# Split-operand scores, taken twice, in three attention layers of a gated transformer kernel

## What was changed

Layer 0 stays as it is. In layers 1 to 3 queries and keys are split into a high and a low fp32r part. Four heads (32 rows) make a group; a group's operands are stacked on contraction rows 0 to 95 (high, low, high of the queries against high, high, low of the keys), by transfers from SBUF to SBUF; rows 96 and 97 carry the mask and rows 98 to 105 the negated maxima of the four heads in two parts against a head indicator. Scores are first taken with queries on partitions (sc), for the maximum alone; this is negated, split, transposed (mx, mT) and moved to rows 98 to 105. Then they are taken again, shifted, with keys on partitions (st), and ScalarE writes the exponential straight from PSUM to PT. A matmul per tile and chunk of 102 or 103 keys (pv) gives the unnormalised values and the sums in 36 columns; VectorE divides (nd). Projections of layers 2 and 3 follow as matmuls of their own (cT, pj). The next unit's sc and mx lie between the steps of a unit.

```diff
+G4 = 4
+GK = G4 * SK
+CK = 103
+PARTS = [(0, 103), (103, 103), (206, 102)]
+STEPS = 2 * len(PARTS)
+MAXES = [(0, 6), (6, 12), (12, 16)]
+SCORES = [[(0, 0, GK, 0), (1, 0, 154, GK)], [(1, 154, GK, 0), (2, 0, GK, 154)], [(3, 0, GK, 0)]]
...
+    def slot(m, before=(), mid=(), late=(), end=(), follows=True):
+        l, u = m // U + 1, m % U
+        st = [[("st", l, u, n)] for n in range(STEPS)]
+        nxt = (m + 1) // U + 1, (m + 1) % U
+        sc = [[("sc", *nxt, i)] if follows else [] for i in range(UT)]
+        mx = [[("mx", *nxt)], [("mT", *nxt)]] if follows else [[], []]
+        nd = cT = pj = norm = xt = []
+        if u or l == NL - 1:
+            p = (m - 1) // U + 1, (m - 1) % U
+            s = 2 * p[0] + 1
+            nd = [("nd", *p)]
+            if p[0] == 1:
+                nd += stats(s, p[1])
             else:
...
+                cT = [("cT", *p)]
+                pj = [("pj", *p)] + stats(s, p[1])
+            norm, xt = [("ln_apply", s, p[1])], [("xt", s, p[1])]
+        if l == 1:
+            norm, xt = norm + xt, []
+        quant = f2 = norm6 = xt6 = q3 = []
+        if 6 <= m < 6 + U:
+            w = m - 6
+            quant, f2, norm6 = [("quant", w)], [("f2", w)] + stats(6, w), [("ln_apply", 6, w)]
+            xt6, q3 = [("xt", 6, w)], [("q", 3, w)]
+        behind = m + 1 >= 8
+        return (list(before) + ([] if behind else sc[0]) + nd + st[0] + st[1] + quant + cT + st[2]
+                + (sc[0] if behind else sc[1]) + list(mid) + st[3] + pj + f2 + st[4] + (sc[1] if behind else [])
+                + mx[0] + st[5] + norm + list(late) + [("pv", l, u, 0)] + mx[1] + xt + norm6 + xt6
+                + [("pv", l, u, 1)] + q3 + list(end))
...
+                elif kind == "kx":
...
+                    sp.wait_ge(k_split, l)
+                    if l >= 2:
+                        sp.wait_ge(k_ready, B * (l - 1))
+                    for g in range(G4):
+                        for r, half in ((0, 0), (32, 0), (64, 1)):
+                            sp.dma_start(kstack[r:r + 32, g, :].bitcast(F32),
+                                         ksplit[32 * g:32 * g + 32, half, :].bitcast(F32)).then_inc(k_in, 16)
...
+                elif kind == "q":
...
+                    if m == 0:
+                        sp.wait_ge(ones_set, 3)
+                    if m >= U:
+                        sp.wait_ge(st_full, STEPS * (m - U + 1))
+                    emptied(sp, item)
+                    for g in range(G4):
+                        for r, src in ((0, q_hi), (32, q_lo), (64, q_hi)):
+                            sp.dma_start(Qs[r:r + 32, u, g, :].bitcast(F32),
+                                         src[32 * g:32 * g + 32, m % 2, :].bitcast(F32)).then_inc(q_in[m % 2], 16)
+                elif kind == "mT":
...
+                    emptied(sp, item)
+                    for g in range(G4):
+                        sp.dma_start(Qs[98:106, u, g, :].bitcast(F32),
+                                     mTs[32 * g:32 * g + 8, m % 2, :].bitcast(F32)).then_inc(max_in[m % 2], 16)
...
+                elif kind == "kE":
+                    _, l, b = item
+                    pool.wait_ge(k_in, 192 * l)
+                    if l >= 2:
+                        pool.wait_ge(st_full, STEPS * (number(l - 1, (b + 1) * U // B - 1) + 1))
+                    pool.tensor_tensor(
+                        Ks[0:96, b, :].rearrange("p (g h k) -> p g h k", g=G4, h=G4),
+                        kstack[0:96, :, b * SK:(b + 1) * SK].bitcast(F32).rearrange("p g (a k) -> p g a k", a=1)
+                        .broadcast_to([96, G4, G4, SK]),
+                        own4[0:96, :].rearrange("p (a h b) -> p a h b", a=1, b=1)
+                        .broadcast_to([96, G4, G4, SK]), ALU.mult).then_inc(k_ready, 1)
...
+                elif kind == "st":
...
+                    if n == 0 and m == 0:
+                        filled(act, ("PV", 0, U - 1))
+                    if n == 0 and m == U + 1:
+                        filled(act, ("back1", U - 1))
+                    if n == 0 and m >= 2:
+                        act.wait_ge(nd_full, m - 1)
+                    act.wait_ge(st_full, STEPS * m + n + 1)
+                    act.activation(PT[0:CK, m % 2, 2 * n:2 * n + 2, :],
+                                   TB[n % 2][0:CK, :].rearrange("p (c n) -> p c n", c=2),
+                                   ACT.Exp).then_inc(pt_ready, 1)
...
+                elif kind == "sc":
...
+                    t = UT * number(l, u) + i
+                    if i == 0 and t:
+                        dve.wait_ge(max_ready, number(l, u))
+                    for c, (h0, h1) in enumerate(MAXES):
+                        dve.wait_ge(scores_full, 3 * (total("S") + t) + c + 1)
+                        dve.tensor_reduce(mxu[:, i, h0:h1], SC[c][:, 0:SK * (h1 - h0)]
+                                          .rearrange("p (h k) -> p h k", k=SK), AX.X, ALU.max
+                                          ).then_inc(scores_taken, 1)
+                elif kind == "mx":
...
+                    dve.wait_ge(scores_taken, 3 * (total("S") + UT * (m + 1)))
+                    if m:
+                        filled(dve, ("mT", (m - 1) // U + 1, (m - 1) % U))
+                    else:
+                        dve.wait_ge(ones_set, 1)
+                    top = mxu[:, :, :].rearrange("p i (g h) -> p i g h", g=G4)
+                    link(dve.tensor_scalar(mxs[:, :, :, 0:4], top, -1.0, None, ALU.mult))
+                    dve.scalar_tensor_tensor(out=mxs[:, :, :, 4:8], in0=top, scalar=-1.0,
+                                             in1=mxs[:, :, :, 0:4].bitcast(F32), op0=ALU.mult,
+                                             op1=ALU.subtract).then_inc(max_ready, 1)
+                elif kind == "nd":
...
+                    dve.wait_ge(nd_full, m + 1)
+                    if m >= U + 1:
+                        filled(dve, ("cT", (m - 1) // U + 1, (m - 1) % U))
+                    sums = SC[3][:, 0:36 * UT * G4].rearrange("p (a n) -> p a n", n=36)
+                    link(dve.reciprocal(rd[:, :, :], sums[:, :, 32:36]))
+                    dve.tensor_tensor(mix[:, :, :, :], sums[:, :, 0:32].rearrange("p a (h d) -> p a h d", d=8),
+                                      rd[:, :, :].rearrange("p a (h d) -> p a h d", d=1)
+                                      .broadcast_to([P, UT * G4, 4, 8]), ALU.mult).then_inc(mix_ready, 1)
+                    dve.wait_ge(mix_ready, m + 1)
+                    if l == 1:
+                        link(update(unit(u), mix[:, :, :, :].rearrange("p a h d -> p (a h d)"), tg[:, l:l + 1]))
+                elif kind == "pj":
...
+                    ps = filled(dve, item)
+                    update(unit(u), ps[:, 0:UQ], tg[:, l:l + 1]).then_inc(evac_dve, 1)
+                    emptied(dve, item)
...
+                elif kind == "sc":
...
+                    t = UT * m + i
+                    if i == 0:
+                        pe.wait_ge(q_in[m % 2], 192 * (m // 2 + 1))
+                        pe.wait_ge(k_ready, B * (l - 1) + b + 1)
+                        pe.wait_ge(mask_in[b], 32 * l)
+                        if m == 0:
+                            pe.wait_ge(ones_set, 3)
+                        if m == U:
+                            pe.wait_ge(g_ready, B * E * FT)
+                    for c, pieces in enumerate(SCORES):
+                        pe.wait_ge(scores_taken, 3 * total("S") + max(0, 3 * (t - 1) + c + 1))
+                        for g, k0, k1, at in pieces:
+                            ins = pe.matmul(SC[c][:, at:at + k1 - k0], Qs[0:98, u, g, i * P:(i + 1) * P],
+                                            Ks[0:98, b, GK * g + k0:GK * g + k1], start=True, stop=True)
+                        ins.then_inc(scores_full, 1)
+                elif kind == "mT":
...
+                    ps = acquire(pe, item)
+                    pe.wait_ge(max_ready, number(l, u) + 1)
+                    for i in range(UT):
+                        ins = pe.transpose(ps[:, i * P:(i + 1) * P],
+                                           mxs[:, i].rearrange("p g n -> p (g n)").bitcast(F32), ident)
+                    ins.then_inc(misc_full, 1)
+                elif kind == "st":
...
+                    k = STEPS * m + n
+                    if n == 0:
+                        pe.wait_ge(max_in[m % 2], 64 * (m // 2 + 1))
+                        if m == 0:
+                            pe.wait_ge(ind_in, 64)
+                            pe.wait_ge(pt_copied, 3 * total("T"))
+                        if m == U:
+                            pe.wait_ge(ytmp_ready, B * E)
+                    if k >= 2:
+                        pe.wait_ge(pt_ready, k - 1)
+                    for r in range(2):
+                        g, (k0, w) = (2 * n + r) // 3, PARTS[(2 * n + r) % 3]
+                        ins = pe.matmul(TB[n % 2][0:w, r * UQ:(r + 1) * UQ],
```

(191 more changed lines are left out.)

295 lines of the change are left out of this document (155 added, 140 removed), and 3 rows, old and new, of the table tiles.

## The program it belongs to

```python
x = x + tanh(g_xattn[l]) * attention_l(layernorm(x), ctx)      # l = 0 .. 3
x = x + tanh(g_ffn[l]) * ffn_l(layernorm(x))
# attention of layers 1 to 3, per batch and head:
scores = (q @ k.T) / sqrt(8)            # q: 512 x 8, k: 77 x 8; plus a mask in layers 1 and 3
p = softmax(scores, axis=-1)
ctx = p @ v                             # layers 2 and 3: ctx @ Wo.T + bo
# ffn: layer 0 a linear in e4m3, layer 1 eight experts (two chosen per row, gated gelu),
#      layer 2 a linear in e4m3, layer 3 eight experts (one chosen per row), layernorm
```

## The kernel as it stood

| | |
|---|---|
| median of 3 runs | 607.95 us |
| the profiled execution's span | 606.5 us |
| TensorE matmuls busy | 495.2 us (82%) |
| TensorE weight loads busy | 341.3 us (56%) |
| VectorE busy | 406.2 us (67%) |
| ScalarE busy | 230.8 us (38%) |
| GpSimd busy | 199.7 us (33%) |
| layer 1's attention, about | 105 to 180 us |
| attentions of layers 2 and 3, about | 372 to 535 us |

### Profiler output for the unedited kernel

One profiled execution on the slowest core, in us unless ns is written; L12 is line 12 of the kernel. 1 busy time (PEld: TensorE's weight loads), 2 busy tenths in 40 slices (PEclk: granted clock), 3 DMA queues, 4 the chain that ended last, 5 costly groups with the idle time before them and its releaser, 6 DMA issues.

```text
span 606.5 us, 6310 instructions
## 1 busy us (share of the span) xinstructions
PE 495.2 (82%) x2060; PEld 341.3 (56%) x2060; DVE 406.2 (67%) x939; ACT 230.8 (38%) x449; POOL 199.7 (33%) x133
## 2 busy tenths in 40 slices
PE   4867678789888999899898995885686678999894
PEld 3545455557666666555564662564554446677572
DVE  3989988977775454362555338787988976743454
ACT  3341554435534343364342432443442345302102
POOL 3215633353432325224242224552143334400001
PEclk9986999979997999899997998997987979899998
DMA  8900000000000000000003000000000000000000
GB/s 324 400 4 0 1 1 1 0 1 1 2 0 1 0 2 0 0 1 18 1 1 138 1 0 1 1 0 2 1 1 0 0 1 1 1 0 1 0 2 35
DMA packets 3055, 14.27 MB, mean 24 GB/s; under 512 B 720, under 2 KB 1104, under 8 KB 2640
## 3 DMA queue, kind: packets, MB, share of 16 engines
q1 hardware_dynamic: 2016, 12.97, 5.4%
q10 hardware_dynamic: 1008, 0.91, 0.5%
HBM read 13.35 MB, written 0.52 MB: 23 GB/s over the span
## 4 chain that ended last, share of the span: by engine, by line
PE 53%; DVE 27%; ACT 10%; issue 6%; POOL 2%; DMA 1%; POOLq 0%; SPq 0%; DVEq 0%; ACTq 0%
PE TB L1362 9%; PE SC L1236 7%; PE MB L1265 5%; DVE mx L954 4%; PE SC L1337 4%; PE SC L1336 4%; PE SC L1335 4%; DVE probs L960 4%; ACT probs L691 3%; PE TB L1252 3%; PE SC L1399 2%; PE SC L1401 2%; PE SC L1400 2%; ACT PT L702 2%; DVE PT L1100 2%
## 5 line engine op out<-in xcount | busy, mean ns | idle before, releaser
L572 POOL TENSOR_TENSOR probs<-probs,rden 128x1232 f32<-128x1232 f32 x32 | 72.3, 2258 | 163.1 <-DVE rden L974 163.1
L1100 DVE SCALAR_TENSOR_TENSOR PT<-SC,col,PT 128x512 f32<-128x512 f32 x64 | 48.0, 749 | 80.7 <-ACT PT L748 61.6
L1236 PE MATMUL SC<-Kp,xnT 128*128 128x385 f32 (+1 forms) x192 | 92.8, 595 | 6.3 <-ACT xnT L685 2.9
L1252 PE MATMUL TB<-sqw,probs 128*128 128x128 f32 x320 | 50.6, 293 | 47.5 <-ACT PT L702 34.8
L691 ACT ACTIVATE probs<-probs 128x770 f32<-128x770 f32 x64 | 42.2, 710 | 99.7 <-DVE probs L960 99.7
L1362 PE MATMUL TB<-PT,w 128*128 128x512 f32 x128 | 69.0, 621 | 10.6 <-DVE PT L1100 10.6
L1265 PE MATMUL MB<-PT,Vp 128*128 128x256 f32 (+1 forms) x320 | 74.8, 391 | 0.0
L1335 PE MATMUL SC<-x_part,w_hi 128*128 128x512 f32 x128 | 73.8, 576 | 0.0
L1252 PEld LDWEIGHTS TB<-sqw,probs 128*128 128x128 f32 x320 | 37.2, 145 | 64.1 <-ACT PT L702 42.4
L748 ACT ACTIVATE PT<-SC,col 128x512 f32<-128x512 f32 x64 | 43.9, 687 | 74.8 <-PE SC L1337 74.8
L1265 PEld LDWEIGHTS MB<-PT,Vp 128*128 128x128 f32 (+1 forms) x320 | 63.4, 199 | 14.4 <-issue 6.0
(11 more groups left out here) (186 smaller groups left out, 768.1 us busy)
## 6 DMA issues: line engine op xcount, KB each, us to landing
w<-w_in SPq DMA_DIRECT2D x1, 4096.0 KB, 15.1
kv<-kv_in SPq DMA_DIRECT2D x4, 512.0 KB, 8.1
w<-w_in SPq DMA_DIRECT2D x1, 2048.0 KB, 19.6
kv<-w_in SPq DMA_DIRECT2D x1, 2048.0 KB, 7.6
sqw<-sqw_in SPq DMA_DIRECT2D x1, 808.0 KB, 12.4
x<-x_in SPq DMA_DIRECT2D x1, 512.0 KB, 3.8
out<-x SPq DMA_DIRECT2D x2, 256.0 KB, 2.0
row<-row_in ACTq DMA_DIRECT2D x1, 378.5 KB, 6.8
```

Source lines behind the costliest of these rows:

```text
L572: pool.tensor_tensor(pv, pv, rden[:, k % 3, :].rearrange("p (h a) -> p h a", a=1) .broadcast_to([P, H, SK]), ALU.mult).then_inc(probs_read ...
L1100: dve.scalar_tensor_tensor(out=gg[:, j % 2, :], in0=SC[2 * (j % 2)][:, :], scalar=col[:, bass.ds(e * 2 * FT + (COL["b1"][0] + j), 1)], in1 ...
L1236: ins = pe.matmul(dst, q, Kp[l % 2][:, u * B // U, SK * h0:SK * h1], start=True, stop=not masked)
L1252: ins = pe.transpose(TB[n % 2][0:m, P * (c - c0):P * (c - c0) + P], probs[:, k % 3, k0:k0 + m], ident)
```

## Timing with the edit

The edit cost 13.7% of the run time.

The changed kernel takes 691.82 us, the median of 3 runs (689.39 to 693.8), against 607.95 us: ratio 1.137, with a 95% interval of 1.132 to 1.142. It is 84 us slower where 35 us faster were forecast. The profiled execution's span is 690.0 us.

The account below looks back on a forecast made before the run. TensorE was taken to bound units at about 17 us: 33 us saved over twelve, plus about 6 us for structures not built, minus about 4 us exposed, 35 us off; 573 us, between 548 and 600 us 8 times in 10.

Parts of the forecast that it names:

- VectorE carries most of the time in the attentions, and its relief is 4.3 us a unit: Layers 1 to 3: VectorE loses 6.3 us per 256 queries, gains 2 us of small operations; 52 us over 12 units.
- The rounding steps of layer 2: Layer 2's 2265 ns rounding step seems to wait behind GpSimd's normalisation; removing that may free 2 to 3 us in four units.
- TensorE sets a unit at about 17 us: Attentions of layers 1 to 3: TensorE bounds each unit of 256 queries at about 17 us, against about 18.5 and 20.4 us.
- two passes over the scores: TensorE computes scores twice, about 5,500 columns a unit; at 401 ns for 512 columns, 4.3 us.
- the product with the values: On TensorE, 24 small fp32 matmuls a unit with probabilities as weights; at two loads of 190 ns each, 9.1 us.
- 3.5 us for the rest: On TensorE, transposes, projection, queries and normalised rows add about 3.5 us a unit.
- Four microseconds for the exposed copies and transfers: At two starts the maximum, its copy and a transfer stand exposed, costing about 4 us.
- Six microseconds saved on block matrices and mask rows: Block matrices and mask rows are no longer built, saving about 6 us.
- The way to the other side: Unoverlapped weight loads, or query and maxima transfers delaying shifted scores: 21 us a unit, about 617 us; slower overall 0.14.

## Looking back

### Why the prediction was wrong

**The outcome.** The kernel became 84 us slower (ratio 1.137). The main cause is on TensorE, in two parts that nearly add. The first is the clock under the product of probabilities and values. It loads 128 columns of weights for 36 columns that it streams, and while it ran TensorE's granted clock fell from 1.00 to 0.50 with no gap in its work; 24 records took 2.6 us at the higher level and 5.0 us at the lower. With the operands of that product alone exchanged the kernel took 661.6 us (ratio 1.085): 32 us. The second is the queue: SyncE issues the twelve transfers of the next queries 0.63 us apart, and in four units TensorE waits 24.8 us for the last of them. With one transfer instead of twelve in layer 3 the kernel took 669.9 us (ratio 1.098): 24 us. With both it took 641.2 us (ratio 1.051), 53 us less. (These gains are differences of the ratios to the kernel before, which took 611 us beside these runs.)

**VectorE carries most of the time in the attentions, and its relief is 4.3 us a unit: about right in size, and of no use.** From 372 to 535 us of the kernel before VectorE was busy for about 131 us, in the same layers of the kernel after for 88 us: 5.3 us a unit less. The rounding steps of layer 2 are in this, for which the prediction had set another 2 to 3 us in four units; their mean fell from 2265 to 776 ns. TensorE took over as the bound at a length that left nothing of this.

**TensorE sets a unit at about 17 us: this step failed.** The prediction added up TensorE's records (4.3 us for two passes over the scores, 9.1 us for the product with the values, 3.5 us for the rest) at durations from rows of the kernel before, where the granted clock was 0.86 to 0.92 in the attentions, and let TensorE never wait. The clock was 0.56 in layers 2 and 3. A unit took 26.1 us there (208.5 us for eight), 19.3 us of it TensorE's own work (154.07 us, preparation of layer 3 included) and 6.8 us waiting, which the sum had put at nothing. The two passes over the scores took 6.7 us a unit (45.5 and 34.3 us for twelve units) instead of 4.3 us. That the product came out in size (111.0 us for twelve, 9.25 us) was luck: at full clock it is 5.2 us, two loads a matmul at about 108 ns, not 190 ns. The price of a load was too high and the clock too good, and the two errors met. A small slip stands beside this: four units in 75 us are 18.75 us each, not 18.5 us, which is 1 us in the forecast.

**Four microseconds for the exposed copies and transfers: too small by the queue.** The prediction counted the two starts, where nothing else runs beside the maximum, its copy and its transfer. But twelve issues 0.63 us apart and a landing of 1.9 us stand between the queries of layer 3 and their scores, which the order wants early in the next unit; in four units that is 24.8 us of waiting. The rest of TensorE's waiting in layers 2 and 3, about 30 us, is spread; the largest parts are 10.2 us for VectorE's division and 7.2 us for the transfers of the maxima.

**Six microseconds saved on block matrices and mask rows: the other way.** The preparation of layer 1 in layer 0's stream cost 11 us more. Layer 0's eight tiles took 81.3 instead of 68.3 us between GpSimd's first and last normalisation: GpSimd's fill of 3.60 us held VectorE, and 48 narrow records took 4.25 and 2.27 us of TensorE's time. With the fill on ScalarE and most of these matmuls left out the kernel took 681.6 us (ratio 1.119).

**The way to the other side.** The prediction had named a way to a slower kernel, transfers of queries and maxima that hold up the shifted scores, with 21 us a unit and 617 us. It was the right kind of trouble, but the queries held up the first scores, and the clock was not in it; all slower outcomes together had a chance of 0.14.

**What stays open.** With all three edits (operands exchanged, one transfer, less preparation) the kernel took 633.5 us (ratio 1.036), so 22 us of the 84 are not taken back by any run. By the traces some 15 us of them lie between layer 0's last tile and the first experts: 104.5 us with the three edits, 89.4 us before the change. The largest single wait there is one of about 8 us in layer 1's last unit, where TensorE waits for an exponential that ScalarE's list has behind an operation of the experts; no run took it away. Nor is it settled what the clock would be without any waits: with the operands exchanged it was 0.70 in layer 1 and 0.75 in layers 2 and 3, against 0.93 and 0.87 before the change. Extra matmuls between the groups of the product lifted it from 0.56 to 0.68 in layers 2 and 3 and shortened that stretch by 6 us, but the kernel took 700.2 us (ratio 1.148), as layer 1 lost more.

### What to carry to other kernels

Before a wide matmul is replaced by many that stream fewer columns than they load, ask what TensorE's clock will do there: durations from rows at the higher level don't hold once the clock has fallen, and which operand is loaded decided 32 us here at equal record counts and nearly equal cost of a record at either level. A value that is moved by many small transfers from one queue costs its issue time in series, 0.63 us each here, so place the use that much later or make the transfers fewer. When one list gives every engine its order, look at what stands ahead of the items on the new chain: one operation ahead of an exponential kept TensorE waiting for about 8 us here. Relief of the engine with the most busy time is worth only the distance to the next one, counted with its waits.

### What the runs showed of the hardware

TensorE's granted clock fell during a row of matmuls without a gap (128 columns loaded for 36 streamed, from 1.00 to 0.50) and rose during an equally unbroken row of the same number of records with the operands exchanged (36 loaded for 128 streamed, from 0.50 over 0.80 to 1.00). At full clock the two rows cost nearly the same, 2.77 and 2.82 us for 24 records with the end of the last one; at the lower level a record took about 0.2 us in either form (13 in 2.57 us and 10 in 2.00 us).

SyncE's queue issued transfers of 32 KB between places in SBUF 0.63 us apart, and each landed 1.9 us after its issue on the median. An operation of VectorE on 128x128 elements took 3.67 us beside a copy of 3.60 us on GpSimd, and 0.29 us just before it.
